# Key and value jobs of a cross-attention loop placed two to a pair of steps instead of one

**Profiler page.** How to read it: one execution, slowest core, us unless ns; L and a number is a source line. 1 busy time by engine, 2 the same in 40 slices (tenths; PEclk the granted TensorE clock), 3 DMA queues, 4 the chain that set the end, 5 groups by cost and what they waited for, 6 DMA issues and landing times. The chain is left out here.

```text
span 816.7 us, 15478 instructions
## 1 busy us (share of the span) xinstructions
PE 704.3 (86%) x6184; PEld 432.6 (53%) x6184; DVE 542.2 (66%) x1061; ACT 483.0 (59%) x665; POOL 97.0 (12%) x165
## 2 busy tenths in 40 slices
PE   5896999999999999999998894699995578658984
PEld 4652455655556555565554453456653455447873
DVE  6596798877787777888980069666655768441224
ACT  3431687777777777777779755565553356324221
POOL 1105200013200132000015002100000200110000
PEclk9897799999999999999999998799997869959998
DMA  8669055423553245443600000600000060000000
GB/s 296 114 105 142 12 79 79 61 37 59 79 78 53 38 67 79 65 53 53 124 2 2 2 1 0 219 1 2 2 2 0 1 206 1 15 1 1 1 1 26
DMA packets 23982, 44.06 MB, mean 54 GB/s; under 512 B 8744, under 2 KB 17192, under 8 KB 21220
## 3 DMA queue, kind: packets, MB, share of 16 engines
q1 hardware_dynamic: 23080, 42.56, 29.0%
q10 hardware_dynamic: 832, 0.53, 0.3%
HBM read 17.13 MB, written 0.52 MB: 22 GB/s over the span
## 5 line engine op out<-in xcount | busy, mean ns | idle before, releaser
L641 DVE TENSOR_REDUCE mx<-ps 128x1 f32<-128x512 f32 x448 | 282.8, 686 | 61.9 <-PE ps L753 61.2
L577 ACT ACTIVATE PT<-ps 128x1024 f32<-128x1024 f32 x256 | 259.8, 1025 | 59.6 <-PE ps L771 59.0
L787 PE MATMUL ps<-PT,Vg 128*32 128x256 f32 x2048 | 161.2, 393 | 0.9 <-issue 0.7
L753 PE MATMUL ps<-stack,QSx 48*128 48x512 f32 x512 | 141.2, 509 | 6.3 <-DVE mx L647 3.1
L771 PE MATMUL ps<-QTx,stack 50*128 50x256 f32 x1024 | 116.3, 289 | 4.8 <-ACT QTx L596 2.5
L771 PEld LDWEIGHTS ps<-QTx,stack 50*128 50x128 f32 x1024 | 105.0, 189 | 21.6 <-ACT PT L577 8.3
L753 PEld LDWEIGHTS ps<-stack,QSx 48*128 48x128 f32 x512 | 55.9, 188 | 107.3 <-DVE mx L641 51.8
L787 PEld LDWEIGHTS ps<-PT,Vg 128*32 128x32 f32 x2048 | 42.3, 108 | 36.8 <-ACT PT L577 2.5
L1290 PE MATMUL ps<-identb,big 128*128 128x128 bf16 x464 | 37.3, 232 | 23.3 <-PEq L1009 12.5
L1519 DVE TENSOR_REDUCE Qg<-ps 128x2 f32<-128x512 f32 x64 | 41.3, 685 | 15.7 <-PE ps L1322 15.2
L1453 ACT ACTIVATE Vg<-ps 128x1024 bf16<-128x1024 bf16 (+2 forms) x40 | 35.5, 892 | 23.4 <-PE ps L1290 20.8
(11 more groups left out here) (280 smaller groups left out, 883.4 us busy)
## 6 DMA issues: line engine op xcount, KB each, us to landing
stack<-kpt SPq DMA_DIRECT2D x168, 128.0 KB, 4.6
ctxn<-in_ctx_dram SPq DMA_DIRECT2D x8, 512.0 KB, 10.0
ctxT<-in_L_ffn_w_dram SPq DMA_DIRECT2D x8, 512.0 KB, 7.2
big<-in_L_ffn_w_dram SPq DMA_DIRECT2D x8, 512.0 KB, 7.6
stack<-kpt SPq DMA_DIRECT2D x48, 64.0 KB, 2.4
kpt<-in_L_attn_Wqkv_w_dram SPq DMA_DIRECT2D x1, 768.0 KB, 4.8
X<-in_x_dram SPq DMA_DIRECT2D x1, 512.0 KB, 4.6
out_dram<-X SPq DMA_DIRECT2D x2, 256.0 KB, 2.2
```

Of the source, the lines that this page charges most:

```text
L577: act.activation(PTs[s % 4], ST[s % 2], ACT.Exp, scale=SCALE).then_inc(s_probs, 1)
L641: dve.tensor_reduce(mx[:, g % 2, u % 8, u // 8:u // 8 + 1], max_bank(n), AX.X, ALU.max).then_inc(s_max_reduced, 1)
L753: pe.matmul(max_bank(n), QSx[t, g % 2, r // 2, :], stack[t, g % 2, r // 4, 512 * c:512 * c + 512], start=True, stop=True).then_inc(s_max_s ...
L787: mm = pe.matmul(ACC[32 * j:32 * j + 32, 0:L], Vg[:, g % 2, v0:v0 + 32], PTs[s % 4][:, L * j:L * j + L], start=(t == 0), stop=(t == SPG - 1))
```

**Old kernel.**

- median of 3 runs: 817.93 us
- the profiled execution, its own time: 818.43 us
- its span in the trace: 816.7 us
- mean granted TensorE clock: 0.931
- PE / PEld / DVE / ACT / POOL busy: 704.3 / 432.6 / 542.2 / 483.0 / 97.0 us
- DVE L641 (one M unit's maximum), x448: 282.8 us, 686 ns each, 61.9 us idle before them
- ACT L577 (one step's exponentials), x256: 259.8 us, 1025 ns each
- ACT L592 (a K job's read), x24: 16.5 us, 689 ns each, 31.5 us idle before them
- ACT L608 (half of a V job's read), x64: 21.1 us, 383 ns each, 25.2 us idle before them
- PE L807 (K jobs), two matmuls to a job, x48: 30.7 us
- PE L812 (V jobs), eight matmuls to a job, x256: 38.7 us

**Computes.**

```
qh = (q @ Wq + bq)  -> 16 heads of 16          # 256 rows per batch
kh = (ctx @ Wk + bk) -> 16 heads of 16         # 4096 rows per batch, 128 channels in
vh = (ctx @ Wv + bv) -> 16 heads of 16
scores = einsum('bhqd,bhkd->bhqk', qh, kh) / 4
attn = softmax(scores)
out = einsum('bhqk,bhkd->bhqd', attn, vh) @ Wo + bo
```

**Patch.** Two of the placing tables get other numbers. Keys of the second and third set stand at pairs -4, -4, 0, 0, 4, 4, 9, 9 in place of -4, -3, 0, 1, 4, 6, 8, 10, and values at 21, 21, 25, 25, 30, 30, 39, 39 in place of 19, 21, 23, 25, 26, 35, 39, 44. Number, size and order of the jobs of each kind stay as they are, and nothing else is touched.

```diff
 C_PERIODS = (-17, -17, -16, -16, -15, -15, -14, -14)
 V0_PERIODS = (-17, -16, -15, -14, -13, -12, -11, -10)
 K1_PERIODS = (-8, -7, -6, -5, -3, -2, 1, 3)
-K_PERIODS = (-4, -3, 0, 1, 4, 6, 8, 10)
-V_PERIODS = (19, 21, 23, 25, 26, 35, 39, 44)
+K_PERIODS = (-4, -4, 0, 0, 4, 4, 9, 9)
+V_PERIODS = (21, 21, 25, 25, 30, 30, 39, 39)
```

**Effect.** The kernel now needs 0.78% less time.

The changed kernel took 811.5 us (median of 4 runs, 809.93 to 812.39) against 818.23 us for the kernel before in the same comparison (816.04 to 819.33): 6.7 us less, ratio 0.9922 with a 95% interval of 0.9898 to 0.9945. The span of the profiled execution went from 816.7 to 808.2 us, the granted TensorE clock from 0.931 to 0.934.

A forecast was written before the change was run, and what follows sets the result against it. TensorE was taken to set the pace of the cross-attention loop. Savings of 3.0 us (couples) and 0.6 us (bank waits) sum to 3.6 us of 817.9, giving 814.3 us; predicted 814.4 us, range 811.8 to 817.6.

The forecast's parts named there:

- the entry of the second job of each couple: Cross-attention loop, TensorE: the second job's entry is saved, 0.15 us for each of 20 couples, 3.0 us.
- the wait for a PSUM bank goes away where a key job stood beside a query job: Two later key sets: one meeting fewer in each, next step no longer 1.64 instead of 1.25 us; 2 x 0.3 = 0.6 us.
- this wait would be nearly nil behind a couple: Step behind each couple: second job lasts 1 us, longer than ScalarE's 0.69 us read, so hardly any bank wait.
- The case against: Behind all 20 couples: full 0.39 us bank wait returns, costing 7.8 us against 3.6 gained, 822 us; slower given 0.08.

**Why the prediction had the direction and the cause, and about half of the size.**

The forecast was 814.4 us, from a gain of 3.6 us (its own sum gives 814.3); measured were 811.5 us and a gain of 6.7 us (interval of the ratio 0.9898 to 0.9945), just below the forecast's range of 811.8 to 817.6 us.

The main cause of the gain: TensorE sets the pace of the cross-attention loop (busy 303.3 of 307.0 us). The loop goes by pairs of steps, each with matmuls for maxima (of the next group of heads, taken by VectorE), scores and sums. Key and value jobs for later groups stand between pairs, and share three PSUM banks with the maxima. A job uses the whole 128 x 128 array between matmuls that use parts of it (48 or 50 rows and 128 columns for maxima and scores, 128 rows and 32 columns for the sums). A lone job costs TensorE 1.09 us (values) or 1.05 us (keys); a job directly behind another of its kind costs 0.89 or 0.86 us. The change made 20 such followers: 20 x 0.19 = 3.8 us. With only the sums matmuls put between the two jobs of each couple, at the end of the same pair and with the same work on the other engines, both cost a lone job's price again (1.09 us for values, 1.05 to 1.06 us for keys) and the loop went from 301.66 to 305.77 us. With four value jobs in a row the price was 3.77 us, 1.09 + 3 x 0.89. The Trainium skill's page "TensorEngine Tiling (Array Packing)", section Key Properties, says that changing the tiling mode drains TensorE. By that rule a lone job adds one change (sums, job, maxima, where there was sums, maxima) and a follower none; the runs agree with it, at 0.19 us for the pair of long intervals between matmul starts at a job's entry and exit. Whether the 0.19 us is the drain alone or also a weight load that can't start under it was not separated.

Point by point:

- The forecast said that TensorE bounds the loop, that no work goes away, and that what is gained is the entry of the second job of each couple. That is right in kind; half of what is gained lies at the exit of the first job (0.09 us) and half at the entry of the second (0.10 us). The sum put it at 0.15 us for a couple (3.0 us in all), read where a key job and a short query job touched in the old trace: there the one cost 0.08 us less and the other 0.06 us less than alone. It is 0.19 us (3.8 us), so this term was mis-sized by 0.8 us.
- The forecast said that the wait for a PSUM bank goes away where a key job stood beside a query job, 0.6 us for two places. That is right: the step behind went from 1.64 to 1.25 us twice, less 0.14 us in each place that the two touching jobs had saved: 0.5 us. With a key couple put beside the query job again the loop was 0.54 us longer.
- The forecast said that this wait would be nearly nil behind a couple. That is right: the step behind takes 1.23 to 1.24 us in all 20 places. The case against, that a wait of 0.39 us comes at every couple and the kernel ends at 822 us, did not come about.
- The step that failed is what the sum left out: it counted what touches a job, and took the boundaries between groups of heads as unchanged, without a reason. Ahead of the job that turns the queries TensorE waited 0.6 us in the old kernel, since VectorE inserts three short operations (L652, L655, L656) between the last maximum of a group and the first of the next, while both engines run at nearly the same pace, and the three PSUM banks that they share come free later. The new table puts a value couple just in front of that step in three groups, where the old one had no job at all, and the wait is hidden: 1.87 us became 1.27 us, three times, 1.8 us in all. With that couple moved three pairs on, the wait came back and the loop was 1.88 us longer; with a single lone value job moved to that pair in the old kernel and no couples, the loop was 1.83 us shorter.
- The three terms are 3.8 + 0.5 + 1.8 = 6.1 us of the 6.38 us that the loop lost; the other 0.3 us is not assigned. The span shrank by another 2.1 us outside the loop (0.7 ahead of it, 1.4 behind it); the same parts differ by up to 4.6 us between the eight profiled executions, with the same code there, so this is not put down to the change.

That the standing together matters most, and not the better places, is shown by the old kernel with all jobs alone at nearly the new places, one of them in front of the boundary: its loop was 2.41 us shorter than before, not 6.38.

**What to carry to other kernels.**

Where a loop runs matmuls on parts of the array, put the jobs that need the whole of it directly behind one another: here each one that follows another costs 0.19 us less, while the three PSUM banks are read in time (ScalarE reads a key job in 0.69 us, and the job behind it lasts 0.86 us). A short job behind a long one lost more by a bank wait (0.39 us) than the two saved by touching (0.14 us). And where two engines run at nearly the same pace, look for the few extra operations of the one that follows (0.6 us at a group's end) and put the other's independent work there: one number in the table of places was worth 1.8 us. When a schedule is changed, list for each stall of the old trace whether a job now stands in front of it, not only what each job costs.

**What the runs showed of the hardware that was not expected.**

- The extra 0.19 us is paid once for a row of jobs, up to the four that were tried: 1.09, 1.98 and 3.77 us for one, two and four value jobs. In all eight traces the matmuls of value jobs start 0.11 us apart, but 0.21 us from the first to the second of a row and 0.20 to 0.21 us from the last to what stands behind.
- It made no difference which partial tiling is in front or behind: in the kernel with the sums between the two jobs, a value job between the scores (50 rows) and the sums (32 columns) cost 1.09 us, the same as one between the sums and the maxima (48 rows).
- The whole time of the program is a blunt measure of a change in the loop: with the lone jobs at nearly the new places the loop lost 2.41 us and the median 0.3 us (817.63 against 817.9 us), while the length between two fixed instructions agreed with the expected sums to 0.3 us in all six kernels built after the result.
